# A graph convolution and expert kernel: reordered prologue, dense one-hots exchanged between ScalarE and VectorE, last tiles of layer 1 closed as two, one and one

## The edit

In the prologue, x is multiplied in 13 pairs of tiles with the two halves of each PSUM tensor used in turn, and the product of a pair is issued behind the transposes of the next. ACT takes over the absolute value of the edge weights, the casts of the iotas and the copies of the edge columns out of PSUM. DVE starts the statistics of x earlier; what it did for sources, spans and tile numbers moves behind them, and the reduction of the degrees moves ahead of the checks of the groups' limits. The clearing of the dense matrix moves from one POOL memset to five ACT copies. The loads of gW and src change places in SP's queue. In layer 1, ACT makes the wide dense one-hots with two instructions each and DVE the narrow ones with one. The last block of layer 1, tiles 2 and 3, becomes two blocks of one tile.

```diff
-B1 = [(21, 4), (17, 4), (13, 4), (9, 4), (6, 3), (0, 2), (4, 2), (2, 2)]
-SLOT1 = [0, 0, 0, 0, 0, 0, 2, 0]
+B1 = [(21, 4), (17, 4), (13, 4), (9, 4), (6, 3), (0, 2), (4, 2), (3, 1), (2, 1)]
+SLOT1 = [0, 0, 0, 0, 0, 0, 2, 0, 1]
+XP = [(s, min(2, NT - s)) for s in range(0, NT, 2)]
...
 # gpsimd
-        pool.wait_ge(s_hn_out, 16 * len(XB))
-        pool.wait_ge(s_xT, len(XB))
-        p.memset(dense_A[:, :, :], 0.0).then_inc(s_A_clear, 1)
...
 # scalar
+        a.activation(bnmr[:, 0:1], eps[:, 0:1], ACT.Sqrt).then_inc(s_table, 1)
+        act.wait_ge(s_ew_in, 32)
+        a.activation(lew[:, ROW:2 * ROW], lew[:, 0:ROW], ACT.Abs).then_inc(s_abs, 1)
...
         x_root(0, 0, first_half)
-        for b in range(4):
-            x_norm(b)
-        x_root(1, first_half, NT)
-        for b, (s, n) in enumerate(XB):
-            if b >= 4:
-                x_norm(b)
-            act.wait_ge(s_xT, b + 1)
-            a.activation(hT[:, :, 0:n * T], psN[:, :, 0:n * T], ACT.Copy).then_inc(s_xT_sb, 1)
-            act.wait_ge(s_t1, s + n)
-            a.activation(agg[:, s * D:(s + n) * D], psH_f[:, 0:n * D], ACT.Copy).then_inc(s_t1_raw, 1)
+        for p in range(len(XP) + 2):
+            if p < len(XP):
+                if XP[p][0] == first_half:
+                    x_root(1, first_half, NT)
+                x_norm(p)
+            if 0 <= p - 1 < len(XP):
+                x_columns(p - 1)
+            if p >= 2:
+                x_rows(p - 2)
+        act.wait_ge(s_hn_out, 16 * len(XB))
+        for s in range(0, NT, 5):
+            a.activation(dense_A[:, s:s + 5, :], dense_A[:, s:s + 5, :], ACT.Copy, scale=0.0).then_inc(s_A_clear, 1)
...
-                oh = one_hot_s[q % NS]
-                a.activation(oh, iota[:, :], ACT.Abs, bias=nsrc[:, q:q + 1]).then_inc(s_dense_abs, 1)
+                oh = one_hot_d[q % ND][:, 0:w]
+                a.activation(oh, iota_d[:, 0:w], ACT.Abs, bias=nkey[:, q:q + 1]).then_inc(s_dense_abs, 1)
                 act.wait_ge(s_dense_abs, q + 1)
-                a.activation(oh, oh, ACT.Relu, bias=ones2[:, 0:1], scale=-1.0).then_inc(s_dense_s, 1)
+                a.activation(oh, oh, ACT.Relu, bias=ewd[:, q:q + 1], scale=newd[:, q:q + 1]).then_inc(s_dense_d, 1)
...
 # tensor
+        x_pairs(0, 6)
+        sources()
+        x_pairs(6, 8)
         degrees(0)
-        x_block(2)
+        x_pairs(8, 10)
         degrees(1)
-        x_block(3)
+        x_pairs(10, len(XP))
+        x_times_w(len(XP) - 1)
+        spans()
         degrees(2)
-        x_block(4)
         degrees(3)
-        x_block(5)
...
 # vector
         x_rstd(0, 0, sum(n for _, n in XB[:4]))
+        destinations()
+        weights()
         degree_onehots(0)
+        sources()
         for b in range(4, len(XB)):
             x_stats(b)
         x_rstd(1, sum(n for _, n in XB[:4]), NT)
-        for batch in range(1, DEG_BATCH):
-            degree_onehots(batch)
+        degree_onehots(1)
+        tiles_and_sources()
+        degree_onehots(2)
+        spans()
+        degree_onehots(3)
...
-                v.tensor_scalar(one_hot_d[n % ND][:, 0:w], iota_d[:, 0:w], key[:, n:n + 1], ewd[:, n:n + 1],
-                                ALU.is_equal, ALU.mult).then_inc(s_dense_d, 1)
+                v.tensor_scalar(one_hot_s[n % NS], iota[:, :], smod[:, n:n + 1], None, ALU.is_equal).then_inc(s_dense_s, 1)
```

More of the change, by code:

```diff
@@ L106 @@
 LATE_TILES = [t for b in B1[4:7] for t in range(b[0], b[0] + b[1])]
-LAST_TILES = [t for t in range(B1[7][0], B1[7][0] + B1[7][1])]
+LAST_TILES = [t for b in B1[7:] for t in range(b[0], b[0] + b[1])]
 AT_CONV, AT_VARIANCE, AT_RSTD, AT_GAIN, AT_X1, AT_X1_RSTD, AT_HNT = range(1, NE)
@@ L303, in build_inside @@
     iota_d = w_flat[1][2][:, (NT - 16) * D:(NT - 16) * D + 1000]
-    key, ewd, nsrc = (w_flat[1][2][:, 3400 + n * DCH:3400 + (n + 1) * DCH] for n in range(3))
+    nkey, ewd, newd, smod = (w_flat[1][2][:, 3304 + n * DCH:3304 + (n + 1) * DCH] for n in range(4))
     dense_A = hn
@@ L332, in build_inside @@
     s_pre, s_rows, s_cols = sem("s_pre"), sem("s_rows"), sem("s_cols")
-    s_ewc, s_meta = sem("s_ewc"), sem("s_meta")
+    s_meta = sem("s_meta")
     s_srcs = sem("s_srcs")
@@ L351, in build_inside @@
                                                                         "s_dense_take"))
-    s_dense_abs, s_apply, s_dense_add = sem("s_dense_abs"), sem("s_apply"), sem("s_dense_add")
+    s_abs, s_early_act = sem("s_abs"), sem("s_early_act")
+    s_table, s_dense_abs, s_apply, s_dense_add = sem("s_table"), sem("s_dense_abs"), sem("s_apply"), sem("s_dense_add")
     s_carried = sem("s_carried")
@@ L402, in rows, with by_column, in_groups @@
         return t[s * T:(s + n) * T, :].rearrange("(t p) d -> p t d", p=T)
+    def by_column(ps):
+        return ps[:, 0:CH].rearrange("p (c g) -> p g c", c=C)
+    def in_groups(t):
+        return t[:, :].rearrange("p (g c) -> p g c", c=C)
     block = ctx.enter_context(nc.Block())
@@ L408, in _, with load_rows @@
         sp.wait_ge(s_pad, 3)
-        for tile, array, s_in in ((ldst, dst, s_dst_in), (lew, edge_weight, s_ew_in), (lsrc, src, s_src_in)):
+        def load_rows(tile, array, s_in):
             t = tile[:, 0:ROW] if array is edge_weight else tile[:, 0:ROW].bitcast(I32)
@@ L412, in _ @@
             sp.dma_start(t[G - 1:G, 0:REST], array[(G - 1) * ROW:E].rearrange("(p n) -> p n", p=1)).then_inc(s_in, 16)
+        load_rows(ldst, dst, s_dst_in)
+        load_rows(lew, edge_weight, s_ew_in)
         for b, (s, n) in enumerate(XB[:-1]):
             sp.dma_start(hn[:, s:s + n, :], rows(x, s, n)).then_inc(s_x_in[b], 16)
+            if b == 1:
+                sp.dma_start(gW_sb[:, :, :], gW[0].rearrange("(k p) n -> p k n", p=128)).then_inc(s_gw_in, 16)
+            if b == 3:
+                load_rows(lsrc, src, s_src_in)
         sp.wait_ge(s_pad, 4)
         sp.dma_start(hn[0:LAST, NT - 1, :], x[N - LAST:N, :]).then_inc(s_x_in[-1], 16)
-        sp.dma_start(gW_sb[:, :, :], gW[0].rearrange("(k p) n -> p k n", p=128)).then_inc(s_gw_in, 16)
         rows16 = NE * HALF
@@ L569, in _ @@
         p.iota(wide_iota, [[1, NT * SLAB_MAX]], base=0, channel_multiplier=0).then_inc(s_pool, 1)
+        pool.wait_ge(s_pool, 14 + len(list(runs(limits()))) + 2 * len(list(runs(SLAB))))
         pool.wait_ge(s_bo_hi, 1)
@@ L627, in x_root, with x_norm @@
             a.activation(rstd[:, first:last], mv[:, first:last, 1], ACT.Sqrt, bias=eps[:, 0:1]).then_inc(s_sqrt_x, 1)
[L629 to L632, removed]
+        def x_norm(p):
+            s, n = XP[p]
+            act.wait_ge(s_rstd_x, 1 if s < first_half else 2)
+            act.wait_ge(s_x_clean, s // BT + 1)
             for t in range(s, s + n):
@@ L635, in x_norm, with x_columns @@
                              scale=rstd[:, t:t + 1]).then_inc(s_hn, 1)
-        x_root(0, 0, first_half)
-        for b in range(4):
-            x_norm(b)
-        x_root(1, first_half, NT)
-        for b, (s, n) in enumerate(XB):
-            if b >= 4:
-                x_norm(b)
-            act.wait_ge(s_xT, b + 1)
-            a.activation(hT[:, :, 0:n * T], psN[:, :, 0:n * T], ACT.Copy).then_inc(s_xT_sb, 1)
-            act.wait_ge(s_t1, s + n)
-            a.activation(agg[:, s * D:(s + n) * D], psH_f[:, 0:n * D], ACT.Copy).then_inc(s_t1_raw, 1)
+        def x_columns(p):
+            o, n = p % 2 * 2 * T, XP[p][1]
+            act.wait_ge(s_xT, p + 1)
+            a.activation(hT[:, :, o:o + n * T], psN[:, p % 2, 0:HALF * n * T].rearrange("p (f t) -> p f t", f=HALF),
+                         ACT.Copy).then_inc(s_xT_sb, 1)
@@ new lines, in x_rows @@
+        def x_rows(p):
+            s, n = XP[p]
+            act.wait_ge(s_t1, s + n)
+            a.activation(agg[:, s * D:(s + n) * D], psH[:, p % 2, 0:n * D], ACT.Copy).then_inc(s_t1_raw, 1)
+        a.activation(bnmr[:, 0:1], eps[:, 0:1], ACT.Sqrt).then_inc(s_table, 1)
+        act.wait_ge(s_ew_in, 32)
+        a.activation(lew[:, ROW:2 * ROW], lew[:, 0:ROW], ACT.Abs).then_inc(s_abs, 1)
+        a.activation(iota[:, :], iota_i[:, :], ACT.Copy).then_inc(s_early_act, 1)
+        a.activation(iota_b[:, :], iota_i[:, 0:16], ACT.Copy).then_inc(s_early_act, 1)
@@ new lines, in _ @@
+        a.activation(iota_p[:, :], iota_pi[:, :], ACT.Copy).then_inc(s_early_act, 1)
+        act.wait_ge(s_cols, 1)
+        a.activation(in_groups(dcol), by_column(psE[:, 0, :]), ACT.Copy).then_inc(s_early_act, 1)
+        act.wait_ge(s_cols, 2)
+        a.activation(in_groups(ew), by_column(psE[:, 1, :]), ACT.Copy).then_inc(s_early_act, 1)
+        a.activation(ew3[:, :, 0].rearrange("p (g c) -> p g c", c=C), by_column(psE[:, 1, :]), ACT.Copy).then_inc(s_early_act, 1)
+        x_root(0, 0, first_half)
@@ L653, in _ @@
         act.wait_ge(s_dis, 1)
-        act.wait_ge(s_t1_raw, len(XB))
+        act.wait_ge(s_t1_raw, len(XP))
         for s, n in XB[1::2]:
@@ L681, in norm, with wide_onehots @@
                              scale=brstd[:, t:t + 1]).then_inc(s_norm, 1)
-        def source_onehots(i):
```

(134 more changed lines are left out.)

34 lines of the change are left out of this document (1 added, 33 removed).

## The computation

```python
# x [3125, 256] f32; src, dst [50000] int32 (sorted by dst); edge_weight [50000] f32
h = layernorm(x)                              # "normed", over 256 features
ew = clip(abs(edge_weight), 1e-6)
deg = segment_sum(ew, dst) + 1;  dis = rsqrt(deg)
for W, b, g, be in (layer 1, layer 2):        # two graph convolutions
    h_res = h
    xw = h @ W                                # [3125, 256] @ [256, 256]
    msg = (dis[src] * ew * dis[dst])[:, None] * xw[src]
    h = segment_sum(msg, dst) + (dis * dis)[:, None] * xw + b
    h = relu(layernorm(h) * g + be) + h_res
x = x + h
# then 8 experts of three 256x256 matmuls, softmax gates, on layernorm(x):
x = x + sum_e gate_e * expert_e(layernorm(x))
```

## The kernel as it stood

| what | value |
|---|---|
| time, median of 3 runs | 1165.99 us (1163.36 to 1169.51) |
| the profiled execution's own time, and its span | 1170.58 us, 1168.7 us |
| busy: PE, DVE, POOL, ACT | 997.9, 818.8, 628.0, 502.4 us |
| first gather of layer 1, first gather of layer 2 | at 125.0 us, at 529.9 us |
| busy 60 to 100 us: PE, DVE, ACT, POOL | 34.3, 15.7, 12.8, 0 us |
| busy 250 to 350 us: PE, DVE, ACT, POOL | 97.9, 73.0, 39.2, 77.8 us |
| busy 350 to 450 us: PE, DVE, ACT, POOL | 94.5, 70.1, 23.1, 76.0 us |

### Its profile

How to read it: one execution, slowest core, us unless ns; L and a number is a source line. 1 busy time by engine, 2 the same in 40 slices (tenths; PEclk the granted TensorE clock), 3 DMA queues, 4 the chain that set the end, 5 groups by cost and what they waited for, 6 DMA issues and landing times.

```text
span 1168.7 us, 15827 instructions
## 1 busy us (share of the span) xinstructions
PE 997.9 (85%) x5203; PEld 809.9 (69%) x5203; DVE 818.8 (70%) x2026; ACT 502.4 (43%) x920; POOL 628.0 (54%) x651
## 2 busy tenths in 40 slices
PE   1384477989999988883978999999999999999898
PEld 0373354656665765663767888888888888888797
DVE  7855469687869657545676888588788877866754
ACT  0424435243434111112356355454555555557665
POOL 2702577777777777735753676376657656400000
PEclk9987689999999998897989999899999999999999
DMA  5201945444434454524323233332423322110000
GB/s 157 72 20 65 317 142 158 129 125 121 133 111 131 137 169 139 154 76 133 103 81 90 78 95 87 106 92 76 145 64 91 105 91 85 55 45 1 19 1 14
DMA packets 69407, 117.16 MB, mean 100 GB/s; under 512 B 11407, under 2 KB 50790, under 8 KB 69326
## 3 DMA queue, kind: packets, MB, share of 16 engines
q0 software_dynamic: 27552, 75.27, 22.2%
q1 hardware_dynamic: 41774, 40.87, 11.0%
HBM read 99.79 MB, written 16.31 MB: 99 GB/s over the span
## 4 chain that ended last, share of the span: by engine, by line
PE 55%; DVE 20%; issue 6%; ACT 6%; POOL 6%; DMA 5%; DVEq 0%; SPq 0%; ACTq 0%; POOLq 0%
PE psH L1017 18%; PE psE L902 13%; PE psY L1017 8%; POOL ring L607 5%; DMA ring<-table,srcs 4%; PE psH L924 4%; PE psY L924 3%; DVE onehot L1380 3%; ACT hid L760 3%; PE psH L830 2%; PE psY L929 2%; DVE hid_lo L1599 2%; PE psN L968 2%; DVE acc L1663 2%; DVE stats L1445 1%
## 5 line engine op out<-in xcount | busy, mean ns | idle before, releaser
L607 POOL DMA_INDIRECT ring<-table,srcs x574 | 589.5, 1027 | 312.2 <-issue 154.7
L902 PE MATMUL psE<-ring,onehot 128*128 128x256 f32 x1148 | 308.5, 400 | 67.7 <-DMA ring<-table,srcs 60.9
L902 PEld LDWEIGHTS psE<-ring,onehot 128*128 128x128 f32 x1148 | 215.0, 197 | 141.8 <-issue 96.9
L760 ACT ACTIVATE hid<-psH,hid_b,hid_s 128x512 f32<-128x512 f32 (+2 forms) x224 | 163.0, 728 | 191.6 <-PE psH L1017 172.3
L1599 DVE TENSOR_TENSOR hid_lo<-hid,hid_hi 128x512 fp32r<-128x512 f32 (+2 forms) x224 | 140.1, 633 | 146.9 <-ACT hid_hi L763 146.6
L1380 DVE TENSOR_SCALAR onehot<-iota,dm,ew 128x128 f32<-128x128 f32 x574 | 158.4, 360 | 0.3 <-DVE agg L1348 0.3
L763 ACT ACTIVATE hid_hi<-hid 128x512 fp32r<-128x512 f32 (+2 forms) x224 | 131.2, 586 | 7.1
L1017 PE MATMUL psY<-w_hi,hid_hi 128*128 128x256 f32 x400 | 121.1, 303 | 12.6 <-DVE hid_lo L1599 12.6
L1017 PE MATMUL psY<-w_hi,hid_lo 128*128 128x256 f32 x400 | 114.4, 286 | 0.0
L1017 PE MATMUL psY<-w_lo,hid_hi 128*128 128x256 f32 x400 | 114.4, 286 | 0.0
L1436 DVE SCALAR_TENSOR_TENSOR agg<-psE,mask_lo,agg 128x256 f32 x82 | 39.4, 481 | 98.0 <-PE psE L902 96.3
(11 more groups left out here) (252 smaller groups left out, 1437.5 us busy)
## 6 DMA issues: line engine op xcount, KB each, us to landing
ring<-table,srcs POOLq DMA_INDIRECT x574, 2.8
acc<-in_L_ffn_W SPq DMA_DIRECT2D x16, 256.0 KB, 4.2
hn<-in_x SPq DMA_DIRECT2D x6, 512.0 KB, 8.5
normed<-hn SPq DMA_DIRECT2D x6, 512.0 KB, 2.9
table<-agg SPq DMA_DIRECT2D x6, 512.0 KB, 5.3
h_res<-resid SPq DMA_DIRECT2D x5, 512.0 KB, 4.8
h_res<-normed SPq DMA_DIRECT2D x4, 512.0 KB, 5.3
mid<-table SPq DMA_DIRECT2D x1, 2048.0 KB, 13.2
```

Source lines behind the costliest of these rows:

```text
L607: p.indirect_dma_start(ring[:, m % RING, :], None, table[layer], bass.IndirectOffsetOnAxis(ap=srcs[:, col:col + 1], axis=0)).then_inc(s_ga ...
L760: a.activation(hid[:, m, 0:w], psH[:, m, 0:w], ACT.Relu, bias=hid_b[:, l, col:col + 1], scale=hid_s[:, l, col:col + 1]).then_inc(s_hid_fre ...
L902: q.matmul(psE[:, m % 2, 0:D], onehot[:, mc % RING, :], ring[:, mc % RING, :], start=c == 0, stop=c == C - 1).then_inc(s_used, 1)
```

## Measured

The kernel now needs 3.0% less time.

The changed kernel takes 1130.9 us (median of 4 runs, 1129.3 to 1133.4) against 1167.1 us for the kernel before in the same comparison: the ratio is 0.9695 with a 95% interval of 0.9662 to 0.9728, so it is about 36 us faster. The profiled execution took 1133.4 us, its span is 1131.3 us.

A forecast was written before the change was run, and what follows sets the result against it. It took PE's and DVE's equally long lists to bound the prologue, and PE's dense stretch with POOL's gathers around it layer 1. 1166 - 27 - 2 - 4.5 = 1132.5 us; predicted 1132 us, range 1117 to 1148 us.

The forecast's parts named there:

- Prologue: Before layer 1: PE's and DVE's lists both end near 71 us, dis at 84 instead of 111 us; saving 27 us.
- earlier start: Prologue: x's scaling starts at 24 us instead of 36, as DVE's early list loses about 12 us.
- overlapped hand-overs: Prologue: open PE-ACT hand-overs made a block of four tiles 8.4 us or more; in pairs PE needs about 2.8 us each.
- Newton step of 4.9 us: Prologue: one-instruction step toward dis that took 4.9 us while POOL cleared the dense matrix; counted within the 27 us saving.
- Layer 1's dense stretch: Layer 1: exchanged one-hots keep ACT below PE except where a block closes, DVE's relief pays for that; saving 2 us.
- The end of layer 1: Before layer 2's first gather: the chain with two tiles, such as the 1.96 us product, halves; saving about 4.5 us.
- The rest: From layer 2's first gather on: what follows is unchanged, no saving counted.
- The way to a slower kernel: DVE's list holds dis near 105 us, ACT loses 15 us at widest chunks and closings; about 1172 us; slower 0.03.

## Looking back

### Why the prediction was right

**The main cause of the 36 us is the prologue, and in it the path of x through ScalarE and TensorE.** dis, the inverse root of the degrees, is ready 26.7 us earlier (84.4 instead of 111.1 us), and everything behind it moves by that. With only the x path put back (16 tiles scaled and the second root taken before the first eviction, blocks of four handed to and fro), dis fell back to 105.5 us and the time rose from 1130.9 to 1155.3 us.

**Prologue, predicted 27 us, measured 26.7.** The landmarks were close: start of the scaling 24 us (22.6), start of the degree reduction 71 us (71.1), dis 84 us (84.4). The lengths between them were less so, and their agreement at 71 us is in part luck. TensorE was priced at 36 us for x and 12 us for degrees and sources, which from 24 us gives 72. It began at 23.7 us and was done at 69.1, and a pair takes 2.17 us in the trace and not 2.8. VectorE's list was priced at 42 us, which gives 66 and not 71; it took 48.5 us (22.6 to 71.1) and ended last. In the kernel before, the chain of work that ended last runs through TensorE and ScalarE from 38 to 99 us; in the changed kernel it runs through VectorE from 42 us on.

The prediction explained the gain by an earlier start, by overlapped hand-overs and by the Newton step of 4.9 us. It did not name ScalarE's order, the largest single part that was measured: of the 21.1 us that the old x path costs, 15.5 us come from that order and 5.6 us from whole blocks in place of pairs (with blocks of four kept but ScalarE's order new, dis stood at 90.0 us). Of the 15.5 us, some 5 us are the price of the old order beside VectorE's new list, which makes the statistics for the second root later: TensorE idled 13.1 us ahead of its first product there, and 8.1 us in the kernel before. Both changes together were not undone in one run, so how the 26.7 us divide between them is not shown. The other 5.6 us of the 26.7 (dis at 105.5 with the old x path, at 111.1 before) are what the new order of VectorE's list, the new shares of ScalarE and the moved clearing give together under the old x path; the Newton step alone is 4.7 of them. With the old order of VectorE's list alone, dis comes 4.7 us later.

A part that the prediction did not have is TensorE's clock. In the kernel before, the products of the fifth and the sixth block ran at a mean granted clock of 0.64 and 0.69, that is, for a part of the time at the lower of the two levels (0.50):

```profile
82.78 5.78 PE L830 MATMUL psH<-gW_sb,hT 128*128 128x256 f32 x16 [1.16 <-issue]
...
93.89 5.35 PE L830 MATMUL psH<-gW_sb,hT 128*128 128x256 f32 x16 [1.16 <-issue]
```

A block at 1.00 took 3.69 us, so 3.8 us more lay there on the chain that ended last. Ahead of each of the two stood a batch of degree products, a wait of 0.5 us for ScalarE's scaling and eight transposes. The changed kernel has its x products done at 60.0 us, with a granted clock of 1.00 from 20 to 60 us. Why the clock fell was not tested.

**The Newton step.** POOL's memset of the kernel before (105.40 to 110.83 us) lay beside a Newton step of VectorE that took 4.87 instead of 0.18 us and ended with it. With the memset put back, now at another place, a cast of VectorE grew from 0.19 to 2.64 us and ended with the memset: such a hold exists. What it costs depends on which instruction lies beside it, here 2.7 us of dis.

**Layer 1's dense stretch, predicted 2 us, measured 6.1: the term that was mis-sized.** It sat behind "ACT stays below PE except where a block closes; DVE's relief pays for that". ScalarE was indeed loaded, 138 of 160 us between 178 and 338 us, with 2.33 us and not 2.1 us for the widest one-hot, and still did not set the pace. The relief of VectorE was worth more than counted. With the one-hots given back alone, VectorE was busy 126 of these 160 us and waited 19 us for its additions; in the changed kernel it was busy 100 us and waited 50. The wide one-hots had stood in VectorE's queue between the closing of a block and the next addition. At one such place, ahead of the 24th addition, five of them took 3.64 us and TensorE then waited 1.62 us for VectorE; five narrow ones take 1.16 us, and the step fell from 13.0 to 10.3 us. With the one-hots given back alone it is 13.0 us again, and the kernel took 1138.5 us. Of the 6.0 us that are gained from the first gather to the 28th addition, giving them back returned 4.6; of the 6.1 us up to the last addition it returned 2.9, and the rest is not explained. The gather instructions also became shorter, 0.990 us in the mean instead of 1.031 over all 287 of layer 1, and 1.002 with the one-hots given back, so only part of that belongs to the exchange; what the other part comes from stays open.

**The end of layer 1, predicted 4.5 us, measured 3.9.** From the last addition to layer 2's first gather it is 13.8 instead of 17.6 us; with the last two tiles in one block again it is 18.2 us and the kernel took 1135.7 us.

**The rest, predicted unchanged:** 638.1 instead of 638.9 us, while it lies between 635.0 and 637.7 us in the six runs with one part undone. Nothing was changed in that stage, so this is a scatter of some 3 us between executions.

**The way to a slower kernel** needed dis near 105 us and ScalarE pacing the widest chunks. The first came true only where the old x path was put back, the second in no run. Its 1172 us do not follow quite from its terms: 1166 less 6 us (dis at 105 and not 111) and 4.5 us, and 15 us more, are 1170.5.

The single parts undone do not add up to the gain: the old x path 24.4, the old order of VectorE's list 6.8, the clearing on POOL 5.5, the one-hots given back 7.6 and the last block in one piece 4.8 are 49.1 us by medians, for a change worth 36. The intervals reach 4 us to either side, the two paths to dis cover for each other, and the old x path alone also pays the 5 us of its wait for VectorE's new list.

### What to carry to other kernels

Where one engine feeds another through a small buffer, look first at what stands in its queue in front of the first hand-over; work that is needed later belongs under the consumer's busy time. Where two paths join (here x and the edge list, at dis), shorten both, and expect each alone to give less than its own length. And price a move between engines by the slack of both at the place, not by the sum of busy time: here about 100 us more on ScalarE (612 us busy against 513 with the one-hots given back) bought 3 to 7 us because VectorE's queue was what TensorE waited for.

### What the runs showed of the hardware

- A POOL memset of 5.43 us holds a VectorE cast or scalar instruction in f32 to its own end (0.19 us became 2.64 with the clearing back on POOL, 0.18 us became 4.87 in the kernel before), while beside such a memset a bf16 product with two inputs kept its 2.61 us, two f32 steps with two inputs kept 0.19 us and a copy out of PSUM kept 0.27 us.
- The first 16 product records of x, behind PE's long idle time, took 6.0 us in the kernel before and 5.2 and 5.5 us in the two runs with blocks of four; the blocks behind them took 3.69 us. The first eight of the changed kernel took 3.75 us, later ones 1.89. The granted clock was 1.00 in the whole stretch of the kernel before from 20 to 80 us. So a granted clock of 1.00 does not say at which pace the products run. The reason was not followed up.
- Chained Abs and Relu of ScalarE on one tile of 1,000 columns cost 2.33 us busy with 0.5 us of idle time in 14 of them: the wait between the two is hardly seen.
